# First attention: key blocks taken long and short in turn, the row scores masked by a matmul, and a plain maximum on VectorE

**Profiler page.** One profiled execution on the slowest core, in us unless ns is written; L12 is line 12 of the kernel. 1 busy time (PEld: TensorE's weight loads), 2 busy tenths in 40 slices (PEclk: granted clock), 3 DMA queues, 4 the chain that ended last, 5 costly groups with the idle time before them and its releaser, 6 DMA issues. The chain is left out here.

```text
span 3310.9 us, 41018 instructions
## 1 busy us (share of the span) xinstructions
PE 2846.6 (86%) x13928; PEld 2321.6 (70%) x13928; DVE 1836.1 (55%) x3643; ACT 1304.7 (39%) x2427; POOL 1218.2 (37%) x727
## 2 busy tenths in 40 slices
PE   7999999997788888887667678989999898989877
PEld 6787787786566666665455457877777777777765
DVE  4534434545566666555454456666666665656663
ACT  3333333332256555622332213544444443534441
POOL 4454445443467666731120222323132231323222
PEclk9999999998899998998687789999999999999988
DMA  3222222222111111011110110001010000000001
GB/s 114 86 95 94 88 95 86 87 89 91 37 41 30 21 23 30 21 61 61 48 48 33 67 51 20 20 19 38 0 38 10 29 19 19 19 19 19 20 26 54
DMA packets 36856, 154.36 MB, mean 47 GB/s; under 512 B 7496, under 2 KB 8520, under 8 KB 36752
## 3 DMA queue, kind: packets, MB, share of 16 engines
q1 hardware_dynamic: 36752, 153.01, 14.7%
HBM read 137.82 MB, written 2.10 MB: 42 GB/s over the span
## 5 line engine op out<-in xcount | busy, mean ns | idle before, releaser
L694 POOL TENSOR_TENSOR w_lo<-raw,w_hi 128x1024 fp32r<-128x1024 f32 (+1 forms) x288 | 572.0, 1998 | 661.6 <-ACT w_hi L860 659.4
L810 POOL TENSOR_TENSOR a_p_lo<-a_p,a_p_hi 128x1024 fp32r<-128x1024 f32 (+2 forms) x192 | 325.0, 1717 | 178.8 <-ACT a_p_hi L1128 122.9
L860 ACT ACTIVATE w_hi<-raw 128x1024 fp32r<-128x1024 f32 (+1 forms) x272 | 224.7, 843 | 343.5 <-PE Y L406 127.1
L761 POOL TENSOR_TENSOR a_rot<-a_rot,a_by_sin 128x640 f32<-128x640 f32 x64 | 100.3, 1567 | 681.2 <-DVE a_by_sin L1528 681.2
L404 PE MATMUL W<-xt_hi,w_hi 128*128 128x512 f32 (+1 forms) x672 | 266.9, 397 | 18.4 <-issue 7.5
L405 PE MATMUL W<-xt_hi,w_lo 128*128 128x512 f32 (+1 forms) x672 | 265.2, 395 | 0.0
L406 PE MATMUL W<-xt_lo,w_hi 128*128 128x512 f32 (+1 forms) x672 | 265.2, 395 | 0.0
L1566 DVE TENSOR_TENSOR a_pt_lo<-Y,a_pt_hi 128x512 fp32r<-128x512 f32 (+3 forms) x384 | 210.2, 553 | 74.3 <-ACT a_pt_hi L1046 71.7
L1046 ACT ACTIVATE a_pt_hi<-Y 128x512 fp32r<-128x512 f32 (+3 forms) x384 | 186.9, 491 | 149.7 <-PE Y L2132 147.2
L1119 ACT ACTIVATE a_p<-W 128x1024 f32<-128x1024 f32 (+7 forms) x256 | 165.1, 650 | 194.3 <-POOL a_p_lo L810 111.4
L404 PE MATMUL W<-w_hi,xt_hi 128*128 128x512 f32 x592 | 210.6, 356 | 22.7 <-POOL w_lo L694 10.0
(11 more groups left out here) (298 smaller groups left out, 7554.0 us busy)
## 6 DMA issues: line engine op xcount, KB each, us to landing
raw<-in_weights SPq DMA_DIRECT2D x168, 768.0 KB, 4.2
a_k<-a_stage_hi SPq DMA_DIRECT2D x64, 64.0 KB, 2.3
a_q<-a_stage_hi SPq DMA_DIRECT2D x64, 64.0 KB
x<-in_x SPq DMA_DIRECT2D x2, 1024.0 KB, 7.6
a_k<-a_stage_lo SPq DMA_DIRECT2D x32, 64.0 KB, 2.3
a_q<-a_stage_lo SPq DMA_DIRECT2D x32, 64.0 KB
out<-x SPq DMA_DIRECT2D x1, 2048.0 KB, 7.1
f_bias<-in_ffn_b SPq DMA_DIRECT2D x6, 256.0 KB
```

The costliest lines, as they stand in the source:

```text
L694: nc.gpsimd.tensor_tensor(w_lo[to][:, lo:hi], raw[:, slot, lo:hi], w_hi[to][:, lo:hi].bitcast(F32), ALU.subtract).then_inc(sem(f"w_lo_{par ...
L810: nc.gpsimd.tensor_tensor(m.p_lo[j % 4][:, w], m.p[s % 3][:, w], m.p_hi[j % 4][:, w].bitcast(F32), ALU.subtract)\
L860: nc.scalar.activation(w_hi[slot][:, lo:hi], raw[:, slot, lo:hi], ACT.Sign if sign else ACT.Copy)\
```

**Old kernel.**

| | before |
|---|---|
| median of three runs | 3311.83 us (3311.65 to 3314.04) |
| the profiled execution | 3312.73 us |
| its span in the profile | 3310.9 us |
| PE busy | 2846.6 us (86%) |
| DVE busy | 1836.1 us (55%) |
| ACT busy | 1304.7 us (39%) |
| POOL busy | 1218.2 us (37%) |

**Reference program.**

```python
x = x + 0.5 * _L1_ffn_ref(_layernorm(x, axis=-1), ...)
x = x + _L1_attn_ref(_layernorm(x, axis=-1), ...)
x = x + 0.5 * _L1_ffn_ref(_layernorm(x, axis=-1), ...)

def _L1_attn_ref(x, Wq, bq, Wk, bk, Wv, bv, Wo, bo):
    B, L, D, H = (32, 64, 512, 32)
    HD = D // H
    b, l, d = x.shape
    h, hd = (H, HD)
    q = (x @ Wq.T + bq).reshape(b, l, h, hd).transpose(0, 2, 1, 3)
    k = (x @ Wk.T + bk).reshape(b, l, h, hd).transpose(0, 2, 1, 3)
    v = (x @ Wv.T + bv).reshape(b, l, h, hd).transpose(0, 2, 1, 3)
    scores = jnp.einsum('bhqd,bhkd->bhqk', q, k) / math.sqrt(hd)
    causal = jnp.tril(jnp.ones((l, l), bool))
    scores = jnp.where(causal, scores, -jnp.inf)
    att = jax.nn.softmax(scores, axis=-1)
    out = jnp.einsum('bhqk,bhkd->bhqd', att, v)
    out = out.transpose(0, 2, 1, 3).reshape(b, l, d)
    return out @ Wo.T + bo
```

**Modification.** The key blocks are taken in the order 0, 7, 1, 6, 2, 5, 3, 4. ACT rounds those at even places (0, 1, 2, 3) and DVE those at odd places (7, 6, 5, 4), with a maximum of p with itself in place of a copy. DVE forms the low part at places 1 and 3 (blocks 7 and 6), POOL all others. There are four buffers of p, each with the size of its places. Scores of blocks 4 to 7 use one PSUM bank in place of two, and the ring gets a third bank. The causal mask is added to the row scores by a matmul with the identity, and DVE takes a plain maximum in place of the fused add and maximum. The values are projected transposed, with the keys and queries, per group of eight heads, biased by ACT into a transposed tile and turned by PE transposes. The output bias is added to x by POOL and not by DVE, and the first projections are put ahead of the transposes of the second half of x.

```diff
-ACT_HI, POOL_LO = 4, 6
+KEYS = (0, 7, 1, 6, 2, 5, 3, 4)
+P_BLOCKS = (8, 3, 7, 4)
+DVE_LO = (1, 3)
...
-    for t in range(3):
-        yield "v", t
+    for half in range(2):
+        yield "proj", 0, 2, half
...
+def ring_at(n, p):
 
     if n + 2 < H1:
-        for b in range(j // HT + 1):
-            yield "row", n + 2, j, b
-    if n == -2 and j < TT - 3:
-        yield "v", j + 3
-    if j == 2 and 0 <= n + 1 < H1:
+        for b in range(KEYS[p] // HT + 1):
+            yield "row", n + 2, KEYS[p], b
+    if p == 2 and 0 <= n + 1 < H1:
         yield "x", n + 1
-    if n >= 0 and n % 8 == 4 and n // 8 < 3 and j in PROJ_AT:
-        which, half = divmod(PROJ_AT.index(j), 2)
-        yield "proj", n // 8 + 1, which, half
-    if j == 6 and set_before(n) is not None:
+    g, at = (n + 4) // 8, (n + 4) % 8
+    if (n, p) in ((-2, 1), (-2, 2)):
+        yield "vt", 0, p - 1
+    if 1 <= g < KT and at == 0 and p in PROJ_AT:
+        which, half = divmod(PROJ_AT.index(p), 2)
+        yield "proj", g, which, half
+    if 1 <= g < KT and at == 1 and p in (3, 5):
+        yield "proj", g, 2, p // 4
+    if 1 <= g < KT and at == 2 and p in (3, 5):
+        yield "vt", g, p // 4
+    if p == 6 and set_before(n) is not None:
...
-        return Y[:, 2 + RING[key] % 2, :]
+        return (Y[:, 2, :], Y[:, 3, :], W[:, 3, :])[RING[key] % 3]
...
+    def att1_cols(s):
+        return slice(0, T - KEYS[s % TT] * P)
+
+    def att1_scores(s):
+
+        j = KEYS[s % TT]
+        if j < HT:
+            return W[:, 0:2, :].rearrange("p b c -> p (b c)")[:, j * P:T]
+        return W[:, 2, (j - HT) * P:HALF]
...
+                b = m.bias_o[:, :].rearrange("p (one d) -> p one d", one=1).broadcast_to((P, TT, D))
+                pool.wait_ge(sem("turn_in"), (c.ts[1] + 1) * HT)
+                pool.wait_ge(sem("aux"), c.aux)
+                nc.gpsimd.tensor_tensor(x[:, :, :], x[:, :, :], b, ALU.add).then_inc(sem("a1_x_biased"), 1)
+                pool.wait_ge(sem("a1_x_biased"), 1)
...
-                        if n >= 0 and j < POOL_LO:
+                        if n >= 0 and j not in DVE_LO:
...
-                    if s >= 3:
-
-                        wait_lo(act, s - 3)
+                    if s >= 4:
+
+                        wait_lo(act, s - 4)
                     act.wait_ge(sem("a1_st"), s + 1)
-                    src = W[:, 2 * (s % 2):2 * (s % 2) + 2, :].rearrange("p b c -> p (b c)")[:, j * P:T]
-                    nc.scalar.activation(m.p[s % 3][:, att1_cols(j)], src, ACT.Exp, scale=HD1 ** -0.5).then_inc(sem("a1_exp"), 1)
+                    nc.scalar.activation(m.p[s % 4][:, att1_cols(s)], att1_scores(s), ACT.Exp, scale=HD1 ** -0.5).then_inc(sem("a1_exp"), 1)
...
-                        if 0 <= s - 1 < TT * H1 and (s - 1) % TT < ACT_HI:
+                        if 0 <= s - 1 < TT * H1 and (s - 1) % 2 == 0:
...
-                def values(t):
-                    key = ("v", t)
+                def values(g, half):
+                    key = ("vt", g, half)
                     ring_full(dve, key)
-                    nc.vector.tensor_tensor(m.vo[:, t, :], ring_bank(key), m.bias_v, ALU.add).then_inc(ring_freed(key), 1)
+                    nc.vector.tensor_copy(m.vo[:, half * HT:(half + 1) * HT, g * P:(g + 1) * P],
+                                          ring_bank(key).rearrange("p (t c) -> p t c", c=P)).then_inc(ring_freed(key), 1)
...
-                    if b == i // HT:
-                        ins = nc.vector.tensor_tensor_reduce(ring_bank(key)[:, 0:n], ring_bank(key)[:, 0:n], m.row_mask[:, D - n:D], 1.0, NONE,
-                                                             ALU.add, ALU.max, to)
-                    else:
-                        ins = nc.vector.tensor_reduce(to, ring_bank(key)[:, 0:n], AX, ALU.max)
+                    ins = nc.vector.tensor_reduce(to, ring_bank(key)[:, 0:n], AX, ALU.max)
...
-                    nc.vector.tensor_copy(m.p_hi[j % 4][:, w], m.p[s % 3][:, w]).then_inc(sem("a1_hi_dve"), 1)
+                    w = att1_cols(s)
+                    p = m.p[s % 4][:, w]
+                    nc.vector.tensor_tensor(m.p_hi[s % 4][:, w], p, p, ALU.max).then_inc(sem("a1_hi_dve"), 1)
...
-                        if 0 <= s - 2 < TT * H1 and (s - 2) % TT >= POOL_LO:
+                        if 0 <= s - 2 < TT * H1 and (s - 2) % TT in DVE_LO:
...
-                    if RING[key] >= 2:
-                        pe.wait_ge(ring_freed(key), RING[key] // 2)
-                    return ring_bank(key), sem(f"a1_ring_full{RING[key] % 2}")
+                    if RING[key] >= 3:
+                        pe.wait_ge(ring_freed(key), RING[key] // 3)
+                    return ring_bank(key), sem(f"a1_ring_full{RING[key] % 3}")
...
-                def values(t):
-                    if t == 0:
-                        for unit in range(2, 2 + KT):
-                            weights_ready(unit)
-                    bank, full = ring(("v", t))
-                    for k in range(KT):
-                        ins = mm3(bank, *xt(t // HT, k, *blk(t % HT)), *weights(2 + k), k == 0, k == KT - 1)
+                def turn_values(g, half):
+                    ring_done(pe, ("proj", g, 2, half))
+                    bank, full = ring(("vt", g, half))
+                    for t in range(HT):
+                        ins = nc.tensor.transpose(bank[:, t * P:(t + 1) * P], m.vt[:, half * HALF + t * P:half * HALF + (t + 1) * P], ident[:, :])
...
-                    nc.tensor.matmul(bank[:, 0:hi - lo], m.q[h % 4][:, i * P:(i + 1) * P], m.k[h // 2 % 3][:, lo:hi], start=True, stop=True)                        .then_inc(full, 1)
+                    diag = b == i // HT
+                    ins = nc.tensor.matmul(bank[:, 0:hi - lo], m.q[h % 4][:, i * P:(i + 1) * P], m.k[h // 2 % 3][:, lo:hi], start=True, stop=not diag)
+                    if diag:
+                        ins = nc.tensor.matmul(bank[:, hi - lo - P:hi - lo], ident_r[:, :], mask_r[:, :], start=False, stop=True)
+                    ins.then_inc(full, 1)
...
-                    h, j = divmod(s, TT)
+                    h, p = divmod(s, TT)
+                    j = KEYS[p]
...
+                    key = m.k[h // 2 % 3][:, j * P:(j + 1) * P]
                     for half in (1, 0) if j < HT else (1,):
                         lo, hi = max(j * P, half * HALF), (half + 1) * HALF
-                        nc.tensor.matmul(W[:, first + half, lo - half * HALF:HALF], key, m.q[h % 4][:, lo:hi], start=True, stop=half != j // HT)
+                        bank = W[:, half if j < HT else 2, :]
+                        nc.tensor.matmul(bank[:, lo - half * HALF:HALF], key, m.q[h % 4][:, lo:hi], start=True, stop=half != j // HT)
...
+                for which in range(2):
+                    project(0, which, 0)
+                turn(c.ts[1])
+                turned_out(c.ts[1])
+                for which in range(2):
+                    project(0, which, 1)
                 for half in range(2):
-                    for which in range(2):
-                        project(0, which, half)
-                for t in range(3):
-                    values(t)
+                    project(0, 2, half)
```

More of the change, by code:

```diff
@@ L352, in build @@
             at = a.at
-            m.p = [a(f"p{i}", [P, T]) for i in range(3)]
+            m.p = [a(f"p{i}", [P, n * P]) for i, n in enumerate(P_BLOCKS)]
+            m.p_hi = [a(f"p_hi{i}", [P, n * P], F32R) for i, n in enumerate(P_BLOCKS)]
+            low = a.at
+            m.p_lo = [a(f"p_lo{i}", [P, n * P], F32R) for i, n in enumerate(P_BLOCKS)]
             end, a.at = a.at, at
[L355 to L358, removed]
+            m.mask_t, a.at = a("mask_t", [P, P]), low
+            m.bias_o, a.at = a("bias_o", [P, D]), end
             m.mask_t_r = a("mask_t_r", [P, P], F32R)
-            m.bias_qk = a("bias_qk", [P, 8])
+            m.bias_qk = a("bias_qk", [P, 3 * KT])
             m.mx = [a(f"mx{i}", [P, TT + HT]) for i in range(2)]
@@ L530, in wait_hi, with wait_lo @@
     def wait_hi(eng, s):
-        h, j = divmod(s, TT)
-        if j < ACT_HI:
-            eng.wait_ge(sem("a1_hi_act"), h * ACT_HI + j + 1)
-        else:
[L536 to L542, removed]
-        else:
-            eng.wait_ge(sem("a1_lo_dve"), h * (TT - POOL_LO) + j - POOL_LO + 1)
-    def att1_cols(j):
-        return slice(0, T - j * P)
+        h, p = divmod(s, TT)
+        eng.wait_ge(sem(f"a1_hi_{('act', 'dve')[p % 2]}"), h * HT + p // 2 + 1)
+    def wait_lo(eng, s):
+        h, p = divmod(s, TT)
+        before = sum(q in DVE_LO for q in range(p))
+        if p in DVE_LO:
+            eng.wait_ge(sem("a1_lo_dve"), h * len(DVE_LO) + before + 1)
+        else:
+            eng.wait_ge(sem("a1_lo_pool"), h * (TT - len(DVE_LO)) + p - before + 1)
+    def att1_cols(s):
[5 more added lines that the diff above has]
+        return W[:, 2, (j - HT) * P:HALF]
     with nc.Block() as block:
@@ L625, in att1_call @@
                         att1_keys(c, (n + 3) // 2)
```

(132 more changed lines are left out.)

56 lines of the change are left out of this document (22 added, 34 removed).

**After the run.** Run time stayed within half a per cent, down by 0.47%.

The changed kernel took 3299.85 us (median of six runs, 3279.86 to 3307.72), the one before 3312.93 us (six runs too) in the same comparison. The ratio over all runs is 0.9953, with a 95% interval of 0.9939 to 0.9967: by the medians 13 us were won where 107 us were forecast.

The account below looks back on a forecast made before the run. The prediction took a circle of waits between ACT and POOL to bound the 520 us head loop, with POOL's 354 us as floor. Winning about 107 us of POOL's 163 us idle gave 3205 us, between 3160 and 3262.

Parts of the forecast that it names:

- POOL keeps its 354 us: Head loop: POOL gets the same six blocks, so its 354 us of work stay and are the loop's floor.
- two thirds of its 163 us of waiting are won: Head loop: alternating long and short blocks, a fourth buffer and third ring bank win about 107 us of POOL's idle time.
- 36 us of accumulator reads: Head loop, DVE: the 139 ns accumulator read after each masked maximum goes, eight per head, some 36 us in all.
- the slow copies: Head loop, DVE: its copies, 1061 ns for 512 columns, are shed; no total in us was given.
- PE's mask matmuls cost 20 us: Head loop, PE: eight added mask matmuls per head, at most 62 us of overlapping time, 20 us counted as real.
- at worst PE sets the loop, 3342 us: Head loop: PE is the real limit, mask matmuls and moved projections add some 30 us; chance of slower 0.07.

**Why the prediction was wrong.**

The forecast was 3205 us, the measured time 3299.85 us: the direction was right, the size far off. The direction was right by luck: the gain was to come from the head loop, which in the profiled execution is 2.4 us longer than before, and what was won in it lies ahead of the loop, where the sum counted nothing.

**What ate the gain.** In the new order DVE's instructions with two SBUF inputs, and its copies too, stand still while POOL's subtraction runs. Rounding 128 columns took 217 ns before and 2069 ns after, the low part of 128 columns, the same instruction in both, 281 and 1475 ns, the rounding of the eight maxima 299 and 1247 ns. DVE's busy time over the head loop rose from 337 to 460 us, and the loop stayed at 522 us (519.7 before). With DVE's two roundings, of the tiles and of the eight maxima, written so that they read one SBUF tensor (a maximum over an axis of length one) and nothing else altered, 2069 ns became 270 ns, the loop 454.9 us and the kernel 3244.74 us, 0.9784 of before (0.9765 to 0.9802). This is the main cause. (PE's mean granted clock over the loop rose as well, from 0.94 to 0.97, but a run with the mask added twice has 0.97 too and a loop of 521.2 us.) Of these rows the Trainium skill, "SBUF — State Buffer", section "Who interferes with whom", says that DVE and GpSimd share a pair of SBUF ports as an exclusive lock, that a DVE instruction with two SBUF inputs, or a copy or cast in a mode of two ports, contends for it, and that a tensor_reduce on trn2 never does. The traces agree: of the 32 roundings of 128 columns 28 began while POOL subtracted and ended 0.14 to 0.15 us behind it, and as reductions they run through POOL's busy time at 270 ns.

**POOL keeps its 354 us, and two thirds of its 163 us of waiting are won, about 107 us.** (Two thirds are 109 us; the slip is small.) This is the step that failed. The first half held (351 us over the loop). The waiting did not shrink at all, 163.2 to 163.6 us: ACT hardly waited for POOL any more (110.2 to 15.6 us), but POOL and ACT now waited for DVE. To fill one engine's idle time was counted as free for the engine beside it. In the old order the short blocks' work of DVE fell into just that idle time: 30 of the 32 roundings of 128 columns began outside POOL's subtractions. With the two roundings freed, POOL's waiting for ACT's and DVE's roundings over the whole loop was 116 us, against 179 us before: 63 us won. So the new order does win something of what was forecast, once DVE does not stall.

**DVE sheds work, 36 us of accumulator reads and the slow copies.** The eight accumulator reads a head are gone, but the term had the wrong sign: over the loop DVE grew by 123 us. The prediction saw the clue, a copy of 512 columns at 1061 ns, and took it for the price of a copy. It was a copy waiting for POOL: 29 of the 32 began while POOL subtracted, and the other three took 0.42 us each. Put back in the new order, where the eight-column copy ahead of it has waited for POOL's piece already, it took 416 ns (the maximum in its place 680 ns), while the copy of 128 columns went up to 1987 ns.

**PE's mask matmuls cost 20 us; at worst PE sets the loop, 3342 us.** With the mask added twice, 256 matmuls more, the profiled loop was 521.2 us against 522.1 us, at a granted clock of 0.97 against 0.94, and the kernel's median 7 us longer. So PE did not set this loop, and the 20 us were, if anything, too much. Once DVE is freed this may change: with DVE's two roundings freed and all low parts on POOL the loop stood at 459.6 us, PE busy for 367 of 400 us. So even with most of the stall gone the forecast loop of 413 us (520 less 107) was not reached; what holds it there was only read from waits.

**What the sum left out.** Ahead of the loop 28 us were won, the first exponent at 861.3 us and not 889.4 us. With 72 matmuls more ahead of the heads, as many as the change moved from there into the loop, the first exponent was at 874.0 us (one run), so the moved values are some 12.7 us of it; the rest was not told apart. In the profiled execution 8 us of the 28 were gone by the end of the layer (2.4 in the loop, the rest behind it), and 14 more in another layer, told below.

**What to carry to other kernels.**

Before giving an engine's idle time away, look at which instructions of the engine beside it live in that gap: compare durations of one form over the trace, and take a form whose mean is several times its share of columns as a wait, not as a cost. Where DVE works beside POOL on SBUF, prefer for it forms that read one SBUF tensor and that measure the same in and out of POOL's busy time; a reduction over an axis of length one rounded 128 columns in 270 ns here, where a copy or a two-input maximum took 2 us beside POOL. An order that balances the tiles still has to be weighed by who shares what.

**What was not expected of the hardware.**

A later layer, the last attention, whose code the change leaves alone, took 1190.3 us after and 1176.5 us before (first to last write of its tile a_by_sin by ACT). Part of it is a wait of PE for nothing that the profile shows. The waits of that layer, before:

```profile
PE W L404 <- issue: 6.7, 6, 1.1
```

and after:

```profile
PE W L412 <- issue: 15.0, 6, 6.1
```

One such wait is 6.1 us long after, where the longest was 1.1 us. It was there in the run with the one-input rounding too (14.7 us in all, 6.0 us the longest). The queue that carries instructions moved 80 packets after and 60 before, and over this layer alone 29 and 11. The layer's time goes with that number in all eight traces: 1176.5 us with 11 packets, 1187.2 us with 20 (DVE's two roundings freed and all low parts on POOL), 1190.1 to 1190.6 us with 29 (four kernels), 1198.1 us with 38 (all low parts on POOL) and 1210.8 us with 65 (72 matmuls more ahead of the heads). What makes the wait was not tried, and a cause stays open; but 14 us, as much as this change won, can come from a layer that a change doesn't touch.

That POOL was hardly slowed in turn was not expected either: its subtraction of 1024 columns took 2371 ns before and 2378 ns after, while DVE's rounding of 128 columns became over nine times as long. Where DVE is first, POOL's piece does get longer. In the kernel after, 9 of the 32 subtractions of 768 columns began 0.14 to 0.15 us behind one of DVE's, and took 1.97 to 1.99 us where the others took 1.83 to 1.85 us:

```profile
1098.28 0.42 DVE L1668 TENSOR_TENSOR a_p_lo<-a_p,a_p_hi 128x256 fp32r<-128x256 f32 x1
1098.42 1.99 POOL L824 TENSOR_TENSOR a_p_lo<-a_p,a_p_hi 128x768 fp32r<-128x768 f32 x1 [3.15 <-ACT a_p_hi L1143]
```

DVE's pieces take 0.2 to 0.7 us where they are not held, POOL's 1.0 to 2.4 us, so DVE has more to lose.
